# Softmax attention: the context turned in the bank of the shift's rows, and divided at the end

### What is the reference?

```python
q = (x @ Wq + bq).reshape(B, S, 16, 8).transpose(0, 2, 1, 3)   # k and v likewise
scores = jnp.einsum('bhqd,bhkd->bhqk', q, k) * scale
attn = jax.nn.softmax(scores, axis=-1)
context = jnp.einsum('bhqk,bhkd->bhqd', attn, v)
context = context.transpose(0, 2, 1, 3).reshape(B, S, D)
output = context @ Wo + bo
```

### What was edited?

The turn moves from the third step to behind the sixth and from VectorE's ring into the bank that the shift's rows take in ScalarE's ring. It is now a product with a cut of the identity, which keeps 9 of each head's 32 columns (36 in all). ScalarE copies the result to SBUF undivided (`ctxraw`), ahead of its copy of the shift's rows. VectorE divides three of the four query stretches, for all heads, inside the last unit, and the fourth behind it. `j` of a "turn" tells whether rows follow in the same bank.

```diff
@@ -1033,7 +1033,9 @@
                 shift_parts = sb("shift_parts", [P, QT, HG, PARTS], BF16)
                 shift_rows = sb("shift_rows", [HG * PARTS, 2, QH], BF16)
                 ctxT = sb("ctxT", [P, QH])
-                rden = sb("b_rden", [P, 2, QT, HG])
+                rden = sb("b_rden", [P, NT, HEADS])
+
+                ctxraw = sb("ctxraw", [P, NT, HEADS, DK + 1])
                 shift_in = [sem(f"shift_in{s}") for s in range(UNITS)]
                 v_staged = [sem(f"v_staged{b}") for b in range(BATCH)]
                 act_filled, act_drained, dve_filled, dve_drained, values_done = (
@@ -1074,10 +1076,14 @@
                                     yield "values", s, kt - 1, j // 2
                                 elif s or not first:
                                     yield "values", s - 1, KT - 1, j // 2
-                                if kt == 2 and j == 1 and (s or not first):
-                                    yield "turn", s - 1, 0, 0
-                            if kt == 5 and not (last and s == UNITS - 1):
-                                yield "rows", s + 1, 0, 0
+                            if kt == 5:
+                                rows = not (last and s == UNITS - 1)
+                                if s or not first:
+                                    yield "turn", s - 1, 0, int(rows)
+                                if rows:
+                                    yield "rows", s + 1, 0, 0
+                                else:
+                                    yield "norm", 0, 0, UNITS - 1
 
                 def max_tiles(s, lo, hi):
 
@@ -1087,7 +1093,8 @@
                 opening += [("shift", 0, 0, 0), ("rows", 0, 0, 0)]
                 opening += max_tiles(1, 1, MAX_TILES // 2)
                 closing = [("values", UNITS - 1, KT - 1, half) for half in range(2)]
-                closing += [("context", UNITS - 1, 0, 0), ("turn", UNITS - 1, 0, 0)]
+                closing += [("context", UNITS - 1, 0, 0), ("turn", UNITS - 1, 0, 0),
+                            ("norm", 0, UNITS - 1, UNITS)]
 
                 def numbered(work, to_act, to_dve):
 
@@ -1095,14 +1102,15 @@
                     out, scored = [], {}
                     start = to_act
                     for kind, s, a, j in work:
-                        if kind in ("score", "rows"):
+                        if kind in ("score", "rows", "turn", "norm"):
                             out.append((kind, s, a, j, to_act))
-                            to_act += 1
+
+                            to_act += not (kind == "norm" or kind == "turn" and j)
                             if kind == "score":
                                 scored[s, a] = to_act
-                        elif kind in ("max", "turn"):
+                        elif kind == "max":
                             out.append((kind, s, a, j, to_dve))
-                            to_dve += kind == "turn" or j == 0
+                            to_dve += j == 0
                         else:
                             out.append((kind, s, a, j, scored.get((s, a), start)))
                     return out, to_act, to_dve
@@ -1119,7 +1127,7 @@
                 def in_group(work, i, repeat=1):
 
                     for kind, s, a, j, place in work:
-                        size, ring = ((GROUP_DVE, DVE_RING) if kind in ("max", "turn") else (GROUP_ACT, ACT_RING))
+                        size, ring = ((GROUP_DVE, DVE_RING) if kind == "max" else (GROUP_ACT, ACT_RING))
                         slot = place % ring
                         if ring == ACT_RING:
                             bank = banks[slot]
@@ -1141,6 +1149,10 @@
                         step(*w)
                     for w in in_group(closing, HGROUPS - 1):
                         step(*w)
+
+                def turned(bank):
+
+                    return bank[:, QH // 2:QH // 2 + QT * HG * (DK + 1)].rearrange("p (q c) -> p q c", q=QT)
 
                 def positive(n):
                     return not isinstance(n, int) or n > 0
@@ -1245,21 +1257,20 @@
                                                   bank, AX_X, ALU.max, negate=True).then_inc(dve_drained, 1)
                             elif kind == "shift":
 
-                                dve.wait_ge(dve_drained, MAX_TILES - 1 + u * (MAX_TILES + 1) if positive(u)
-                                            else MAX_TILES)
+                                dve.wait_ge(dve_drained, MAX_TILES + u * MAX_TILES)
                                 dve.tensor_tensor(shift[:, s % 2], halves[:, s % 2, 0], halves[:, s % 2, 1], ALU.min
                                                   ).then_inc(shift_ready, 1)
-                            elif kind == "turn":
-
-                                dve.wait_ge(dve_filled, place + 1)
-                                turned = bank[:, 0, :].rearrange("p (q h d) -> p q h d", q=QT, h=HG)
-                                dve.reciprocal(rden[:, s % 2], turned[:, :, :, DK]).then_inc(rden_ready, 1)
-                                dve.wait_ge(rden_ready, u + 1)
-                                dve.tensor_tensor(ctxb[:, QT * s:QT * (s + 1), bass.ds(i * HG * DK, HG * DK)]
-                                                  .rearrange("p q (h d) -> p q h d", h=HG),
-                                                  turned[:, :, :, 0:DK],
-                                                  rden[:, s % 2].unsqueeze(3).broadcast_to([P, QT, HG, DK]), ALU.mult
-                                                  ).then_inc(dve_drained, 1)
+                            elif kind == "norm":
+
+                                dve.wait_ge(act_drained, place)
+                                lo, hi = QT * a, QT * j
+                                dve.reciprocal(rden[:, lo:hi], ctxraw[:, lo:hi, :, DK]).then_inc(rden_ready, 1)
+                                dve.wait_ge(rden_ready, 1 + a // (UNITS - 1))
+                                for t in range(lo, hi, QT):
+                                    dve.tensor_tensor(ctxb[:, t:t + QT, :].rearrange("p q (h d) -> p (q h) d", d=DK),
+                                                      ctxraw[:, t:t + QT, :, 0:DK].rearrange("p q h d -> p (q h) d"),
+                                                      rden[:, t:t + QT, :].rearrange("p q h -> p (q h)").unsqueeze(2)
+                                                      .broadcast_to([P, QT * HEADS, DK]), ALU.mult)
 
                         rounds(dve, step)
 
@@ -1279,6 +1290,13 @@
                                 act.wait_ge(act_filled, place + 1)
                                 act.activation(shift_rows[:, s % 2, :], bank[0:HG * PARTS, :].bitcast(BF16)[:, 0:QH],
                                                ACT.Copy).then_inc(act_drained, 1)
+                            elif kind == "turn":
+
+                                act.wait_ge(act_filled, place + 1)
+                                copied = act.activation(ctxraw[:, QT * s:QT * (s + 1), bass.ds(i * HG, HG), :],
+                                                        turned(bank).rearrange("p q (h d) -> p q h d", h=HG), ACT.Copy)
+                                if not j:
+                                    copied.then_inc(act_drained, 1)
                             elif kind == "context":
 
                                 act.wait_ge(values_done, u * KT + KT)
@@ -1288,6 +1306,8 @@
 
                     @block.tensor
                     def _(pe):
+                        chosen = ident.rearrange("p (h c) -> p h c", h=HG)[:, :, 0:DK + 1]
+
                         def step(kind, i, s, u, a, j, place, bank):
                             b = s // 2
                             if kind == "score":
@@ -1326,11 +1346,12 @@
                                 last.then_inc(act_filled, 1)
                             elif kind == "turn":
                                 pe.wait_ge(ctxT_ready, u + 1)
-                                pe.wait_ge(dve_drained, place - DVE_RING + 1)
+                                pe.wait_ge(act_drained, place - ACT_RING + 1)
                                 for qt in range(QT):
-                                    last = pe.transpose(bank[:, 0, qt * P:(qt + 1) * P], ctxT[:, qt * P:(qt + 1) * P],
-                                                        ident)
-                                last.then_inc(dve_filled, 1)
+                                    last = pe.matmul(turned(bank)[:, qt, :], ctxT[:, qt * P:(qt + 1) * P], chosen,
+                                                     start=True, stop=True)
+                                if not j:
+                                    last.then_inc(act_filled, 1)
                             elif kind == "values":
 
                                 if j == 0:
```

### What did one profiled run look like?

One profiled execution on the slowest core, in us unless ns is written; L12 is line 12 of the kernel. 1 busy time (PEld: TensorE's weight loads), 2 busy tenths in 40 slices (PEclk: granted clock), 3 DMA queues, 4 the chain that ended last, 5 costly groups with the idle time before them and its releaser, 6 DMA issues. The chain is left out here.

```text
span 671.1 us, 14328 instructions
## 1 busy us (share of the span) xinstructions
PE 546.2 (81%) x4881; PEld 297.6 (44%) x4882; DVE 468.1 (70%) x856; ACT 424.4 (63%) x764; POOL 125.3 (19%) x184
## 2 busy tenths in 40 slices
PE   3995499962634999999999899999999965389991
PEld 3895399961400122222222222222222245289991
DVE  4486544428778899999999789999996046724443
ACT  1135355521611699999989678899999945455550
POOL 1000267730010000000000000000003203046651
PEclk9998599995955699999999879999999995579997
DMA  6901111121661000001010010100000000212114
GB/s 185 325 0 41 36 44 47 47 57 39 200 210 61 1 13 27 16 12 37 14 37 15 3 37 13 38 13 10 30 3 1 2 1 0 64 32 48 47 43 138
DMA packets 32605, 33.35 MB, mean 50 GB/s; under 512 B 4006, under 2 KB 27366, under 8 KB 32550
## 3 DMA queue, kind: packets, MB, share of 16 engines
q1 hardware_dynamic: 29606, 26.57, 12.7%
q0 software_dynamic: 2944, 6.04, 3.5%
HBM read 19.89 MB, written 12.45 MB: 48 GB/s over the span
## 5 line engine op out<-in xcount | busy, mean ns | idle before, releaser
L1244 DVE TENSOR_REDUCE halves<-psum 128x2 f32<-128x1024 f32 x256 | 295.4, 1215 | 22.6 <-PE psum L1313 21.6
L1275 ACT ACTIVATE probs<-psum 128x512 f32<-128x512 f32 x512 | 274.5, 595 | 39.4 <-PE psum L1300 33.4
L1345 PE MATMUL psum<-probs,vst 128*32 128x256 f32 x2048 | 166.8, 398 | 7.4 <-ACT ctxT L1285 6.0
L1313 PE MATMUL psum<-kst,qst 48*128 48x512 bf16 x512 | 154.1, 412 | 22.4 <-DVE halves L1244 11.3
L1300 PE MATMUL psum<-qst,kst 51*128 51x512 bf16 x512 | 159.3, 391 | 5.5 <-issue 3.1
L775 PE MATMUL psum<-f_xT,f_w_now 128*128 128x128 f32 x736 | 93.5, 282 | 1.7 <-DVE f_xT L690 0.9
L775 PEld LDWEIGHTS psum<-f_xT,f_w_now 128*128 128x128 f32 x736 | 89.1, 198 | 3.1 <-DVE f_xT L690 1.5
L1345 PEld LDWEIGHTS psum<-probs,vst 128*32 128x32 f32 x2048 | 41.0, 108 | 109.7 <-issue 58.2
L1300 PEld LDWEIGHTS psum<-qst,kst 51*128 51x128 bf16 x512 | 34.0, 94 | 109.2 <-ACT probs L1275 89.1
L800 POOL DMA_INDIRECT f_xin<-h_rows,f_source x46 | 44.5, 968 | 124.8 <-DVE f_dest L660 94.5
L718 ACT ACTIVATE f_w_now<-w_sb 128x1024 f32 x46 | 48.4, 1056 | 30.6 <-PE psum L775 16.5
(11 more groups left out here) (186 smaller groups left out, 467.0 us busy)
## 6 DMA issues: line engine op xcount, KB each, us to landing
w_sb<-L_ffn_w SPq DMA_DIRECT2D x1, 4096.0 KB, 13.2
qst<-q_parts SPq DMA_DIRECT2D x64, 48.0 KB
kst<-k_parts SPq DMA_DIRECT2D x32, 96.0 KB
h_rows<-H SPq DMA_DIRECT2D x8, 256.0 KB, 2.3
work<-ys SPq DMA_DIRECT2D x8, 256.0 KB, 3.7
q_parts<-parts SPq DMA_DIRECT2D x4, 384.0 KB, 3.0
k_parts<-parts SPq DMA_DIRECT2D x4, 384.0 KB, 3.4
X<-L_attn_a_x SPq DMA_DIRECT2D x2, 512.0 KB, 4.5
```

Of the source, the lines that this page charges most:

```text
L1244: dve.tensor_reduce(halves[:, s % 2, half, qt, 2 * pair:2 * pair + 2], bank, AX_X, ALU.max, negate=True).then_inc(dve_drained, 1)
L1275: act.activation(probs[:, a % 4, j, :], bank, ACT.Exp, scale=SCALE).then_inc(act_drained, 1)
L1313: last = pe.matmul(bank[:, j, :], qst[at:at + PROWS, s, pair, qt * P:(qt + 1) * P], kst[at:at + PROWS, b, pair, half * 512:(half + 1) * 51 ...
L1345: last = pe.matmul(VALUE_BANK[32 * h:32 * (h + 1), cols], vst[:, b, a, h, :], probs[:, a % 4, h, cols], start=(a + j == 0), stop=(a + j == ...
```

### How long did it take before?

| what | before |
|---|---|
| median of three runs | 671.09 us (670.78 to 671.15) |
| profiled execution, time | 672.93 us |
| profiled execution, span | 671.1 us |
| PE busy | 546.2 us, 81% |
| DVE busy | 468.1 us, 70% |
| ACT busy | 424.4 us, 63% |
| POOL busy | 125.3 us, 19% |

### What was predicted before the run?

TensorE was taken to set the attention stage's pace. Saving 0.89 against 0.85 us a unit gained 0.6 us, the end cost some 0.6, a draw at about 671; ring stalls, 0.1 us a unit, gave 669.5 us, range 663 to 677.

### Did it help?

The kernel now needs 1.6% more time.

The changed kernel takes 682.5 us (median of four runs, 680.26 to 685.07) against 671.12 us before (four runs, 670.78 to 671.75): a ratio of 1.0163 with a 95% interval of 1.012 to 1.0206. The prediction had 669.5 us and a range of 663 to 677. It missed the time and the side.

A forecast was written before the change was run, and what follows sets the result against it.

The forecast's parts named there:

- ScalarE's copy: Ahead of the copy feeding the shift's transfer: 144 elements, about 0.25 us, mostly absorbed, so 0.15 us added a unit.
- What bounds the stage: Attention stage: three engines run at nearly one pace, TensorE sets it, and half-steps start every 1.11 us between turns.
- The old turn's cost: At the old turn: later scores behind it and a maximum waiting for VectorE, 0.89 us a unit, all of it going.
- the size of the product: New turn on TensorE: eight passes and eight weight loads, only 36 columns streamed, 0.7 us, between 0.5 and 1.0.
- The slower case: Attention units: eight passes cost 1.0 us, late rows expose 0.3 us of transfer; 0.4 us a unit more, 677 us; slower: 0.33.
- the tail: Behind the last unit: one copy more and a 512-wide division instead of a 128-wide one, some 0.6 us more.
- the sum: Per unit in attention: new turn costs of 0.85 us against 0.89 us removed, 0.6 us gained over 15 units.
- VectorE's relief: Attention units: VectorE, freed of the turn's work, should also take out small ring stalls, some 0.1 us a unit.
- ring stalls: Small stalls in the attention units that less VectorE work should take out, some 0.1 us a unit.

### Why was the prediction wrong?

**The main cause.** The change replaced four one-pass float32 transposes by four plain float32 products, which are eight passes and eight weight loads. They hold TensorE 1.01 us a unit instead of 0.59, and the attention stage has 16 units. With that product in bfloat16 and the rest of the change left as it is, a middle unit took 19.35 us instead of 20.15, and the kernel 669.37 us against 671.64 before. With the transposes moved to the new place, still drained and divided by VectorE, a unit took 19.47 us and the kernel 668.84 us against 671.83. The changed kernel without ScalarE's copies ahead of the rows took 19.90 us a unit and 679.54 us against 671.64. The 0.43 us between the last two units is the 0.42 us of the product. ScalarE's copy adds 0.25 us (19.90 to 20.15), and the place by itself takes 0.17 off (19.64 to 19.47). Together that is the 0.51 us by which a middle unit grew from 19.64.

The whole is larger. Of the 11.5 us between the two profiled spans, 5.70 lie in the 13 units that run at full clock, 2.43 in the two in which the clock falls, 3.1 behind the last context copy and 0.25 ahead of the first.

The Trainium skill, "TensorE: Matmul & The Clock Gate", section "Weight-path perf modes — Fast Weight Load (FWL) and DoubleRow", says that fast weight loading is taken for 128 weights of a type other than float32. The trace agrees in direction: four bfloat16 loads of the turn spanned 0.17 us, eight float32 loads 0.97 us.

**What bounds the stage** was read rightly: between turns, half-steps start 1.11 us apart in every kernel, and what lengthened TensorE's turn ahead of the rows went through to the unit almost one to one. **The old turn's cost**, put at 0.89 us a unit, measures 0.87.

**The step that failed is the size of the product.** The prediction counted the eight passes, and then took 0.7 us for them because only 36 columns are streamed. They took 1.01 us. The nearest row that it had, eight such passes of 128 columns in the output stage, was the better guide:

```profile
545.98 0.97 PEld L1427 LDWEIGHTS psum<-bw_sb,b_hT 128*128 128x128 f32 x8 [0.49 <-ACT b_hT L1399]
545.98 1.16 PE L1427 MATMUL psum<-bw_sb,b_hT 128*128 128x128 f32 x8 [0.25 <-ACT b_hT L1399]
```

With 128 columns or with 36, the eight weight loads span 0.97 us, about 0.12 us each, and the passes follow each other at that pace (1.16 and 1.08 us by the same measure), so fewer columns bought little. That the loads set the pace is read from these rows; no run changed them alone.

The prediction had each unit 0.14 us shorter, and it was 0.51 us longer. Of the 0.65 us between them, the product is 0.31, the copy 0.10, the rows 0.12, the relief of VectorE 0.10 and the old turn 0.02. The slower case that it named had the right mechanism, 1.0 us of passes and 0.3 us of exposed transfer, but was kept as the far end. It too lacked the rows' 0.12 us, and it had nothing for the larger loss of the tail.

**ScalarE's copy** was called mostly absorbed and priced at 0.15 us. It costs 0.25, nearly its whole 0.29 us, because it stands ahead of the copy that sends the shift's rows, and the way from rows to the next unit's scores was already 0.31 us longer than its four half-steps (4.75 against 4.44). Its length had been put at about 0.25 us by the ratio to 0.60 us for 512 elements; that ratio gives 0.17 us. **The rows**, 0.20 us when they followed a half-step, cost 0.32 behind a turn, which the sum had not.

**VectorE's relief** was credited within the 0.89 us, and with 0.1 us more for ring stalls, which no run shows: the half-steps start 1.11 us apart before and after. VectorE's part of the old turn was 0.28 us, and it goes without the hand-over too: moved to where the transfer was waited for, VectorE's drain cost nothing. Handing it to ScalarE paid 0.25 us to save that.

**The tail** was put at 0.6 us, for the copy and the wider division. It lost 3.1. From the last context copy to the output stage's first transpose on TensorE it is 3.68 us instead of 2.25. The 1.43 us more are the second pass (0.42), ScalarE's copy and its hand-over (0.33), a reciprocal of 64 columns (0.55 instead of 0.26 us) and a product of 512 (0.69 instead of 0.29). Then TensorE's clock was low: the first eight transposes took 1.94 us instead of 1.06, and the granted clock was 0.50 from 554 to 560 us. Where that stage takes its square root, the tail had lost 3.51 us; some 0.4 came back later.

The clock fell at nearly the same time in the two profiled executions. Before, it was 1.00 from 552 to 553 us and 0.51 from 553 to 556, where TensorE had no work. In the changed kernel it was 1.00 from 552 to 553 us and 0.59 from 553 to 554, and the transposes, which before had started at 544.67, started at 554.48. The idle time just ahead of them does not explain their pace: with it cut from 1.95 to 1.17 us by throwaway products, the eight still took 1.91 us, and with 1.95 us of it in the kernel with the bfloat16 product they took 1.07. What times this fall was not settled.

In mid-stage, the two units in which the clock falls took 27.08 and 21.98 us against 24.50 and 22.13 before, a loss of 2.43 us where two other units lose about 1.0. The same attention code in the kernel with the throwaway products took 26.86 and 20.37 us there, a loss of 0.6 us. This part varies from run to run, as the times do (680.26 to 685.07 us).

### What carries over to other kernels?

Price a replacement for a transpose in passes and weight loads, not in columns: take the span of the nearest row with as many loads of the same type, even where it streams far more. Before an operation is handed to another engine, try it at another place on the engine it is on; beside a transfer that is waited for anyway, a delay that fits the wait was free here, while the copy put ahead of what starts the transfer was paid almost in full. Two delays on different engines at one place did not add here, the longer hid the shorter, so neither can be credited alone.

### What did the runs show of the hardware?

- Four float32 products with 36 columns took about as long as their eight weight loads (0.97 us): the eight passes took 1.01 us to the next instruction, against 0.59 us for four float32 transposes of 128 columns and 0.20 us for four bfloat16 products of 36.
- A long turn on TensorE erased the cost of VectorE's drain behind it: the second score came 0.51 us behind the first after a turn of 0.59 us, and 0.23 us behind it after a turn of 1.01 us.
- TensorE's granted clock was at its lower level (0.50, 1.2 GHz) at the start of the output stage after TensorE had idled 1.95 us in one kernel and 1.17 us in another, and at 1.00 after 1.95 us in a third (from 543 to 544 us). In the kernel before, with 0.94 us idle, it stayed at 1.00 from 545 to 550 us and stood at 0.80 in the mean of 550 to 555.
